# VectorE waits for its own last operation at five places inside the one-hot rows of each strip pair

**Trace summary.** One profiled execution on the slowest core, in us unless ns is written; L12 is line 12 of the kernel. 1 busy time (PEld: TensorE's weight loads), 2 busy tenths in 40 slices (PEclk: granted clock), 3 DMA queues, 4 the chain that ended last, 5 costly groups with the idle time before them and its releaser, 6 DMA issues.

```text
span 3230.8 us, 64211 instructions
## 1 busy us (share of the span) xinstructions
PE 2412.7 (75%) x17807; PEld 1885.4 (58%) x17807; DVE 1985.2 (61%) x6068; ACT 816.1 (25%) x1911; POOL 1712.9 (53%) x1779
## 2 busy tenths in 40 slices
PE   7688888887465656566666665667667699999998
PEld 5344444544455555555555554556555468888887
DVE  3488888886655555567887876777777631111222
ACT  3467676775000000001111110111111131111100
POOL 0577666661677777677777766777666400000000
PEclk9899999997778787578888887987878889999999
DMA  6798787872333333334444433333333322233332
GB/s 209 231 272 252 241 238 233 240 236 66 89 111 110 110 109 110 91 103 124 123 129 126 128 101 93 114 100 111 112 98 107 97 66 98 101 102 101 110 113 92
DMA packets 186028, 435.97 MB, mean 135 GB/s; under 512 B 43251, under 2 KB 89705, under 8 KB 185961
## 3 DMA queue, kind: packets, MB, share of 16 engines
q0 software_dynamic: 93184, 272.74, 28.9%
q1 hardware_dynamic: 89178, 159.17, 15.6%
q10 hardware_dynamic: 3600, 3.28, 0.3%
HBM read 390.51 MB, written 44.51 MB: 135 GB/s over the span
## 4 chain that ended last, share of the span: by engine, by line
PE 41%; issue 18%; POOL 15%; DVE 11%; DMA 4%; ACT 4%; DVEq 3%; SPq 2%; ACTq 0%; POOLq 0%
PE banks L1532 19%; POOL gath L795 15%; PE banks L1336 6%; PE banks L1416 4%; DVE gath L2068 3%; DMA gath<-h_table,idx_slot 2%; PE banks L1240 2%; PE banks L1319 2%; DVE onehot L1853 1%; PE banks L1404 1%; PE banks L1270 1%; DVE gath L2065 1%; DVEq L2056 1%; ACT onehot L888 1%; PE banks L1157 1%
## 5 line engine op out<-in xcount | busy, mean ns | idle before, releaser
L795 POOL DMA_INDIRECT gath<-h_table,idx_slot x1248 | 1258.8, 1009 | 416.2 <-issue 339.8
L1336 PE MATMUL banks<-onehot,gath 128*128 128x128 f32 x4992 | 776.6, 324 | 362.0 <-DMA gath<-h_table,idx_slot 333.9
L1336 PEld LDWEIGHTS banks<-onehot,gath 128*128 128x128 f32 x4992 | 742.1, 236 | 406.1 <-DMA gath<-h_table,idx_slot 312.8
L1532 PE MATMUL banks<-gath,misc 128*128 128x256 bf16 x1875 | 515.1, 275 | 0.0
L1532 PE MATMUL banks<-acc,misc 128*128 128x256 bf16 x2500 | 417.2, 276 | 8.8 <-DVE gath L2211 3.4
L1416 PE MATMUL banks<-gath 128*128 128x400 bf16 x832 | 215.0, 417 | 224.8 <-DVE gath L2068 224.4
L2068 DVE TENSOR_SCALAR gath<-w_qkv 128x400 bf16<-128x400 f32 x832 | 292.1, 422 | 0.0
L1005 ACT ACTIVATE misc<-banks 128x400 f32 (+1 forms) x208 | 93.4, 501 | 751.5 <-PE banks L1416 751.5
L1416 PEld LDWEIGHTS banks<-gath 128*128 128x128 bf16 x832 | 92.2, 117 | 323.7 <-DVE gath L2068 244.6
L1532 PEld LDWEIGHTS banks<-acc,misc 128*128 128x128 bf16 x2500 | 243.2, 98 | 49.0 <-DVE gath L2211 13.6
L793 POOL DMA_INDIRECT rh<-kv_table,idx_slot x208 | 214.8, 1033 | 101.0 <-issue 53.9
(11 more groups left out here) (231 smaller groups left out, 3220.6 us busy)
## 6 DMA issues: line engine op xcount, KB each, us to landing
misc<-counts SPq DMA_DIRECT2D x75, 800.0 KB, 4.3
counts<-misc SPq DMA_DIRECT2D x26, 800.0 KB
gath<-h_table,idx_slot POOLq DMA_INDIRECT x1248
rh<-in_dst_rows SPq DMA_DIRECT2D x106, 128.0 KB
w_qkv<-in_ef_t SPq DMA_DIRECT2D x106, 128.0 KB
q_win<-q_table SPq DMA_DIRECT2D x210, 64.0 KB
rh<-mask_dram SPq DMA_DIRECT2D x424, 8.0 KB
kv_table<-onehot SPq DMA_DIRECT2D x25, 256.0 KB, 2.2
```

Source lines behind the costliest of these rows:

```text
L795: pool.indirect_dma_start(row_slot[:, k, t, :], None, source, row_index).then_inc(gath_done[k][t // HALF], 16)
L1336: last = nc.tensor.matmul(banks[:, 3 * k + c, 0:P], row_slot[:, k, t, c * P:(c + 1) * P], onehot[:, k, t, :], start=(t == 0), stop=(t == T ...
L1532: last = nc.tensor.matmul(banks[:, slot, 0:D], c_slot[:, slot, c, :], parts[n % 2][j][:, c, :], start=(c == 0 and j == 0), stop=(c == NB - ...
```

**Old kernel.**

- measured, median of 3: 3,226.74 us (3,219.02 to 3,228.49)
- the profiled execution: 3,232.81 us, span 3,230.8 us
- PE busy: 2,412.7 us, 75%
- DVE busy: 1,985.2 us, 61%
- POOL busy: 1,712.9 us, 53%
- ACT busy: 816.1 us, 25%
- granted TensorE clock, mean: 0.868 of full
- L795, 1,248 gathers: 1,258.8 us busy
- L2068, 832 operations: 292.1 us busy
- L2065, 832 operations: 175.3 us busy
- first to last start of L2068: 1,373.4 to 2,564.1 us

**Computes.**

```python
def _L3_gnn_ref(feature, W, b, src, dst):
    deg = jax.ops.segment_sum(jnp.ones_like(src, dtype=jnp.float32), src, num_segments=n)
    norm = (jnp.clip(deg, 1.0, None) ** (-0.5))[:, None]
    result = feature @ W + b
    h = feature
    for i in range(1, K_HOPS + 1):
        h = h * norm
        h = jax.ops.segment_sum(h[src], dst, num_segments=n)
        h = h * norm
        y = h @ W + b
        result = result + y * (1.0 - LAMBDA * i)
    return jax.nn.relu(result)
```

```python
msg = jax.ops.segment_sum(norm[:, None] * h[src], dst, num_segments=N)   # GCN, twice
agg = jax.ops.segment_sum(feat[src] * eweight, dst, num_segments=n)      # SAGE
```

**Modification.** VectorE signals a semaphore of its own and waits for it at once, after each half (four operations) of the source one-hots, and after each second operation of the key one-hots but the last. That makes five places in a strip pair. Nobody else waits for these semaphores, and no operation is added or moved.

```diff
+        src_half = sem("src_half")
+        key_pair = sem("key_pair")
...
                     last.then_inc(key_done, 1)
                     for j in range(2):
                         for t in range(ST):
-                            V.tensor_scalar(oh_src[:, j * ST + t, :], iota_f[:, :], src_lo[:, bass.ds(tile0[j] + t, 1)], None, ALU.is_equal)
+                            last = V.tensor_scalar(oh_src[:, j * ST + t, :], iota_f[:, :], src_lo[:, bass.ds(tile0[j] + t, 1)], None, ALU.is_equal)
+                        last.then_inc(src_half, 1)
+                        dve.wait_ge(src_half, s * 2 + (j + 1))
                     dve.wait_ge(key_done, s + 1)
                     for t in range(2 * ST):
                         last = V.tensor_scalar(oh_key[:, t, :], key_iota, key_tile[:, k, t:t + 1], None, ALU.is_equal)
+                        if t % 2 and t < 2 * ST - 1:
+                            last.then_inc(key_pair, 1)
+                            dve.wait_ge(key_pair, s * (ST - 1) + (t // 2 + 1))
                     last.then_inc(oh_strip, 1)
```

**Predicted.** In the counts-building passes two nearly level loops, GpSimd's and VectorE's, set the time, VectorE's becoming the longer. 94 us added, 80 absorbed or won back: about 14 us slower, 3,240 us, range 3,180 to 3,295.

**After the run.** Run time went up by 2.4%.

| | before | with the change |
|---|---|---|
| median | 3,222.88 us (4 runs, 3,194.36 to 3,228.49) | 3,293.51 us (4 runs, 3,290.93 to 3,295.27) |
| ratio | | 1.024, 95% interval 1.0196 to 1.0283 |
| span of the profiled execution | 3,230.8 us | 3,290.1 us |
| first to last start of the key one-hots | 1,190.7 us | 1,244.6 us |

The kernel became 2.4% slower, about 77 us by the ratio (0.024 x 3,222.88) and 71 us by the medians. Of the 59 us between the two profiled spans 54 lie in the stage of the counts. Each trace is of one execution, and that of the kernel before was 10 us slower than its median (3,232.8 us), so sums made from the traces are good to some 10 us. Lines moved by two to four: L1853 is L1855 now, L1944 is L1946, L2060 is L2062, L2065 is L2067, L2068 is L2072, L795 is L797.

What follows compares the result with a forecast made beforehand.

Steps and rivals of the forecast that it cites:

- 94 us of waits: Counts-building passes: five added drains cost VectorE about 0.9 us a strip pair, 94 us over 104 pairs.
- 80 us absorbed or won back: Counts stage: of VectorE's 94 us added, 80 us is absorbed or won back, net about 14 us slower.
- two loops run nearly level: Counts-building passes, 1,191 us: GpSimd's and VectorE's loops run nearly level; with the change VectorE's becomes the longer.
- 50 to 60 us as relief: GpSimd's gathers in the counts stage: 50 to 60 us of the 72 us in long gathers would go.
- the 74 us of waits: VectorE's waits for TensorE's group sums, 74.2 us: can absorb most, though partly the shadow of late gathers.
- the long gathers are VectorE's doing: Counts stage: GpSimd seems held up until VectorE has a bubble; some 72 us is in a few long gathers.
- The strongest way to the other side: Stall sets the period, a drain costs only 0.15 us; GpSimd's 60 us returns less 15: 3,180 us; faster outcome 0.34.

**Why the prediction was wrong in its size.**

**The main cause of the outcome.** The kernel got 2.4% slower (3,222.88 to 3,293.51 us) because the five waits made VectorE's own loop longer: from the one-hots of a group to its sum it took 8.88 us where it was 7.53, 1.35 us more, 140 us over the 104 strip pairs. Giving VectorE the same length in plain work (four more one-hots a pair and no wait, 8.87 us) made the kernel 2.71% slower, so it is the length that counts and not that it was made of waits. One wait in the key one-hots, two in the source one-hots and three in the key one-hots gave 0.27, 0.39 and 0.91 us more a pair, and 0.48%, 0.70% and 1.71% more time.

**The step that failed.** The prediction forecast 14 us: 94 us of waits less 80 us absorbed or won back. Measured were 71 us by the medians, 77 by the ratio. The waits cost 140 us and not 94, and this 46 us is the larger part of the miss. The rest is that less came back than 80 us: 140 less 71 to 77 is 63 to 69.

**That two loops run nearly level, and VectorE's becomes the longer: right.** VectorE's waiting for the group sums went from 74.2 to 17.7 us, and GpSimd's for TensorE rose from 54.8 to 155.8 us. With the five waits put into the fp32 one-hots, where they cost 2.13 us a group, VectorE waited 0.3 us for the group sums in all.

**The cost of the waits, 0.9 us a strip pair and 94 us in all: too small.** It was 1.35 us and 140 us. By the prediction's own terms a source wait was 0.20 to 0.25 us and a key wait 0.17 to 0.22, which add up to 0.91 to 1.16 us for the five; it went on with the lowest of that.

The two source waits alone cost 0.39 us together, 0.20 us each, as forecast. The three key waits alone cost 0.91 us together, 0.30 us each. Of these, 0.64 us lie within the run of key one-hots (2.78 to 3.42 us, medians), 0.21 us a wait, and that too is as forecast. The other 0.26 us stand behind the run and were in no term: the sum started 0.08 us ahead of the end of the last one-hot before, and 0.18 us behind it with the three waits, 0.20 us with all five, at the median. In front of the sum VectorE's sequencer has register work to do (a load of 0.30 us among it). That load used to start some 3 us ahead of the end of the key one-hots, under the operations still in the queue; with the waits it starts 0.7 us ahead of it (medians), as it stands behind the last wait, and what follows it runs out past the last operation. Where the five waits were moved to the fp32 one-hots, the idle time in front of the key computation rose from 63.1 to 128.5 us in just this way.

Not all of the 0.64 us is waiting. From the start of one key one-hot to that of the next it took 0.34 us without a wait and 0.46 with one between them, 0.12 us more, which makes 0.36 us for three. The rest goes with single operations that take longer: the mean key one-hot took 422 ns before, 462 with the change and 425 with the source waits alone. With the change 233 of the 832 took over 0.44 us, and in 232 of those a gather of GpSimd began or ended; of the 344 key one-hots in which none began or ended, one took so long. Before, 22 were over 0.44 us, and a gather ended in each. So the longer ones go with the edges of gathers; what the two engines meet at there was not tested.

The Trainium skill, "VectorE: DVE Perf Modes", section "The DRAIN you can't avoid", reports eight copies that took 13.88 us with a semaphore after each and with one at the end alike, and says that the semaphore costs nothing extra there. This case does not agree for a semaphore that is also waited for: each such wait cost 0.20 to 0.30 us. The measurement decides. The same section says that a next operation that is not held starts earlier, and with that the trace agrees: eight key one-hots of 0.42 us took 2.78 us back to back.

**80 us absorbed or won back: somewhat too much, and made up of other parts.** VectorE's waiting for TensorE gave back 56 us at the group sums, 8 at the rows' sum (17.6 to 9.8) and 7 at the block's bias (10.0 to 3.1): 71 us, and 140 less 71 is 69, near the measured 71 to 77. These are sums of one trace each, whose spans lie 59 us apart, so 10 us more or less are open. Nothing is needed in this sum for the gathers, of whose time the prediction had counted 50 to 60 us as relief; it did not say how its 80 us divides. That the 74 us of waits "can absorb most" of what is added did not hold for small additions either: one wait a pair added 28 us and made the kernel 15 us slower. The 74 us were 37 waits for TensorE in 104 groups; where there was none, an addition finds nothing that takes it up.

**That the long gathers are VectorE's doing, and that bubbles end them: right in the cause, not in the place.** Every one of the 26 long gathers (over 1.2 us, where the median is 0.946) ended 0.11 to 0.13 or 0.81 to 0.82 us after the end of VectorE's run. When the run was made 1.4 us longer they grew with it, the longest from 3.65 to 5.05 us, and ended at the same two distances. With one wait in the middle the longest was 2.34 us; with all five, 1.22 us. What the gathers took beyond 0.946 us each fell from 73.7 to 28.3 us, 45 us, where 50 to 60 had been forecast. But a bubble inside the key one-hots was not needed: the two waits in the source one-hots alone left one gather over 1.2 us. The Trainium skill, "SBUF — State Buffer", section "A bandwidth-pool intuition that's wrong (but worth ruling out)", has a GpSimd-issued DMA blocked until the end of VectorE's operation and about 115 ns more. The 19 long gathers that ended about 0.12 us after the run agree with that distance; the 7 that ended 0.81 us after it do not, and 227 others that began within a run of source and key one-hots were not held up like that at all.

**What that relief is worth: next to nothing, once VectorE's loop is the longer.** The strongest way to the other side was that GpSimd's 60 us comes back whole, less 15 us for the waits, 3,180 us. At the 0.15 us a wait that it assumed, 15 us is one wait a pair; five come to 78 us, and nothing was said of what would take up the other 63. The relief did not come back whole either. With VectorE's loop of the same length to 0.01 us, the kernel with four more one-hots a pair and no wait, whose gathers had 103 us more of hold-up, was only 0.3% slower than the one with the five waits, with overlapping intervals. With all five waits kept and four of eight key one-hots left out, VectorE took 7.74 us from a group's one-hots to its sum, about as long as before, and the kernel was 0.55% faster than before, 17 us, with 62 us less hold-up. There the two loops are close to level, and GpSimd's time counts for some of its length. How much of the 17 us is the relief, and how much comes from the shorter key run reaching TensorE earlier, stays open. The relief was real, and the waits that brought it made VectorE the limit, so that it could not be cashed.

**What to carry to other kernels.**

When two engines' loops are level, relief for one that is paid for with time on the other can be lost. The payer's waits for others (74 us here) are no budget that is used up first: look at how many of the rounds have such a wait (37 of 104), for an addition to every round finds nothing to hide behind in the others. Here between half and two thirds of each addition was paid, from 28 us on. Price a wait of an engine for its own last operation by the overlap of the run, the signal's way back, and the register work that used to hide behind the queue, 0.20 to 0.30 us each in the strip pair and 0.43 us each in the fp32 one-hots of this case. Before paying, find the fewest waits that do: two waits in the source one-hots ended nearly all long gathers for 0.39 us a pair, and even that was more than it brought (0.7% slower).

**What the runs showed of the hardware that was not expected.**

- Two waits in the source one-hots end the long gathers of the key run behind them. With those two alone, 1 gather was over 1.2 us, though the key one-hots ran unbroken for 2.79 us; with three waits in the key run and none in the source run, 15 were, up to 1.59 us. Before, the 26 long gathers all began 0.8 to 2.5 us after the first source one-hot, around the change from source to key one-hots, and none of the gathers that began later in the key run was long (1.04 to 1.05 us at the mean). Of the 117 gathers that began in that stretch the other 91 were not long. With four more key one-hots a pair, 7 of the 31 gathers over 1.3 us began later, up to 4.7 us after the first source one-hot. What decides which gather is held up, and why the source waits prevent it, was not settled.
- A held-up gather ends at one of two distances from the end of VectorE's run, 0.12 or 0.81 us, with the long run (4.2 us of key one-hots) as with the short one.
- A key one-hot that a gather's beginning or end falls into can take 0.63 us and not 0.42: with the change 232 of the 233 over 0.44 us had one in them.
- The same five waits cost 1.35 us in the strip pair and 2.13 us in the fp32 one-hots, a third of it in register work ahead of the next operation.
